# Window attention, three-period pipeline: transposed scores, values' products and projection moved to other places of the period

**Profiler page.** The page is one execution under the profiler, slowest core; times in us unless marked ns, Lnnn a source line. Parts: engine busy times, 40 slices in busy tenths (PEclk is TensorE's granted clock), DMA queues, the critical chain, the costliest instruction groups (busy, mean ns, idle before and its releaser), DMA issues. The chain is left out here.

```text
span 8924.6 us, 169622 instructions
## 1 busy us (share of the span) xinstructions
PE 7841.7 (88%) x49333; PEld 3835.7 (43%) x49333; DVE 6046.0 (68%) x12076; ACT 4969.3 (56%) x7652; POOL 2028.6 (23%) x2821
## 2 busy tenths in 40 slices
PE   2997999999999999999698889998787899979998
PEld 0334555555555555555222225554222344434444
DVE  6336777777777777777444436665444788868887
ACT  2994777777777777777467752222111344434443
POOL 0002344444444444443333322221000000000000
PEclk9998999999999999999899989999888899989999
DMA  7673333333333333332599979999999221112211
GB/s 270 199 209 93 106 109 119 121 108 108 107 120 121 109 108 107 120 117 86 148 276 287 290 238 302 307 310 277 286 283 272 62 56 45 47 50 56 56 52 33
DMA packets 1122688, 1376.94 MB, mean 154 GB/s; under 512 B 122498, under 2 KB 930626, under 8 KB 1103810
## 3 DMA queue, kind: packets, MB, share of 16 engines
q1 hardware_dynamic: 855424, 1149.91, 43.7%
q0 software_dynamic: 30672, 110.12, 4.7%
q10 hardware_dynamic: 236530, 116.22, 4.4%
HBM read 605.70 MB, written 483.26 MB: 122 GB/s over the span
## 5 line engine op out<-in xcount | busy, mean ns | idle before, releaser
L659 DVE TENSOR_REDUCE at_mx<-at_psS 128x2 f32<-128x512 f32 x2888 | 1890.7, 685 | 111.4 <-PE at_psS L484 40.4
L582 ACT ACTIVATE at_pr<-at_psT 128x1024 f32<-128x1024 f32 x1444 | 1440.2, 1025 | 468.1 <-PE at_psT L494 468.0
L484 PE MATMUL at_psS<-at_ks,at_qs 96*128 96x256 bf16 x5776 | 1002.0, 275 | 47.0 <-DVE at_mx L659 3.2
L494 PE MATMUL at_psT<-at_qs,at_ks 98*128 98x256 bf16 x5776 | 875.6, 274 | 42.4 <-DMA at_qs<-at_nmt 41.8
L1204 PE MATMUL cv_ps<-cv_hin,cv_band 128*128 128x390 f32 x2304 | 773.8, 495 | 80.3 <-POOL cv_band L1192 70.4
L506 PE MATMUL at_psO<-at_pr,at_vs 128*32 128x256 f32 x11552 | 774.7, 386 | 2.1 <-ACT at_pr L582 2.1
L1242 DVE TENSOR_TENSOR cv_z<-cv_d,cv_hin 64x1152 f32<-64x1152 f32 x384 | 549.7, 1432 | 294.5 <-ACT cv_d L1221 288.5
L484 PEld LDWEIGHTS at_psS<-at_ks,at_qs 96*128 96x128 bf16 x5776 | 481.8, 98 | 551.8 <-DVE at_mx L659 428.6
L1327 PE MATMUL ct_ps<-ct_zin,ct_w 96*96 96x512 f32 x1024 | 565.8, 716 | 168.5 <-DVE ct_out L1356 138.0
L1632 ACT ACTIVATE cl_fsq<-cl_ps_p 128x512 f32<-128x512 f32 x512 | 303.6, 593 | 693.5 <-PE cl_ps_p L1505 693.4
L494 PEld LDWEIGHTS at_psT<-at_qs,at_ks 98*128 98x128 bf16 x5776 | 529.7, 97 | 264.7 <-issue 203.1
(11 more groups left out here) (216 smaller groups left out, 13328.6 us busy)
## 6 DMA issues: line engine op xcount, KB each, us to landing
at_qs<-at_parts SPq DMA_DIRECT2D x2166, 64.0 KB, 2.5
at_ks<-at_parts SPq DMA_DIRECT2D x2166, 64.0 KB, 2.5
cv_hin<-hidden SPq DMA_DIRECT2D x192, 594.0 KB, 5.5
hidden_sum<-cv_z ACTq DMA_DIRECT2D x192, 576.0 KB, 6.9
ct_zin<-hidden_sum SPq DMA_DIRECT2D x126, 768.0 KB, 14.9
hidden<-ex_hida SPq DMA_DIRECT2D x72, 1056.0 KB, 5.7
at_ys<-y_normed POOLq DMA_DIRECT2D x152, 384.0 KB, 5.4
stats_xin<-x SPq DMA_DIRECT2D x24, 2048.0 KB, 7.2
```

The lines of the kernel that those rows point to most:

```text
L484: mm = nc.tensor.matmul(psS[:, u % 2, (h % 2) * TOK:(h % 2 + 1) * TOK], qs[0:KQ, m, h, b * TOK + nt * P:b * TOK + nt * P + P], ks[0:KQ, m, ...
L494: mm = nc.tensor.matmul(psT[:, u % 2, h % 2, kt * TOK:(kt + 1) * TOK], ks[0:KM, m, h, b * TOK + kt * P:b * TOK + kt * P + P], qs[0:KM, m, ...
L582: nc.scalar.activation(pr[:, u].rearrange("p h k n -> p h (k n)"), psT[:, u % 2, :, :], ACT.Exp).then_inc(t_exp, 1)
L659: nc.vector.tensor_reduce(mx[:, 2 * hp:2 * hp + 2, b * 2 + nt], psS[:, u % 2, :].rearrange("p (h k) -> p h k", h=2), AX.X, ALU.max).then_i ...
```

**Timings so far.**

| | before |
|---|---|
| time, median of 3 (lowest to highest), us | 8907.05 (8905.11 to 8909.07) |
| profiled execution: time, span, us | 8926.16, 8924.6 |
| busy over the span: PE, DVE, ACT, POOL | 88%, 68%, 56%, 23% |
| inside attention, 2000 to 3500 us: PE, DVE, ACT, POOL busy us | 1399.24, 1161.93, 1095.15, 649.44 |
| granted TensorE clock in that stretch, share of full | 1.00 |
| periods in that stretch (transposes at L521) | 153 |

**Task.**

```python
tok = crop.transpose(0, 2, 3, 4, 5, 1).reshape(b * n, ps * ps, c)
y = _layernorm(tok, norm1_w, norm1_b)
q = (y @ wq).reshape(b * n, ps * ps, HEADS, hd_q).transpose(0, 2, 1, 3)
k = (y @ wk).reshape(b * n, ps * ps, HEADS, hd_q).transpose(0, 2, 1, 3)
v = (y @ wv).reshape(b * n, ps * ps, HEADS, hd_v).transpose(0, 2, 1, 3)
scores = jnp.einsum('bhnd,bhmd->bhnm', q, k) / jnp.sqrt(jnp.float32(hd_q))
attn = jax.nn.softmax(scores, axis=-1)
out = jnp.einsum('bhnm,bhmd->bhnd', attn, v)
out = out.transpose(0, 2, 1, 3).reshape(b * n, ps * ps, c)
tok = out @ wproj + tok
...
acc = acc.at[:, :, row_idx[:, None, :, None], col_idx[None, :, None, :]].add(crop)
x2 = acc * fh[None, None, :, None] * fw[None, None, None, :]
```

**Patch.** A period now alternates units of scores with other work on TensorE. In the old order a pair's four transposed units all stood in the period after its scores; now units 0 and 1 stand at that period's end, and units 2 and 3 at the front of the one after. The values' products of image 0 move to that later period too, and the projection to the middle of the third period after the pair's scores. The order in psM becomes transpose, query and key, projection, values. ScalarE and VectorE are reordered to match: the logarithm, the reciprocal's exponential and the multiplication of a pair's output come at the front of a period, and the spread of its row sums at the end of the one before. GpSimd gathers six pairs behind instead of five. The pipelines of the three engines get a third trailing period. No instruction of the steady period is added or removed.

```diff
--- before.py
+++ after.py
@@ -511,65 +511,66 @@
 
             def step(t, m, has):
                 n, l, o = (m + 2) % U, (m - 1) % U, (m - 2) % U
+
+                def scores(u):
+                    if has(t):
+                        s_unit(t, m, u)
+
+                if has(t):
+                    pe.wait_ge(stacked[m], stack_count(t, m, U) * NST)
+                scores(0)
+                if has(t - 2):
+                    t_unit(t - 2, o, 2)
+                scores(1)
                 if has(t - 1):
-
                     if has(t + 1):
                         after(pe, v_sb, 1, t + 1, 1)
-                    if has(t - 3):
-                        after(pe, p_sb, 1, t - 3, 1)
+                    if has(t - 4):
+                        after(pe, p_sb, 1, t - 4, 1)
                     after(pe, nm2, 1, t - 1, 1)
                     nc.tensor.transpose(psM[0:2 * HEADS * B * 2, 0:P // 2].bitcast(BF16),
                                         nmx[:].rearrange("p a h g -> p (a h g)"), identb[:]).then_inc(nmt_mm, 1)
-                if has(t):
-                    pe.wait_ge(stacked[m], stack_count(t, m, U) * NST)
-                    s_unit(t, m, 0)
-                    s_unit(t, m, 1)
+                if has(t - 2):
+                    t_unit(t - 2, o, 3)
+                scores(2)
                 if has(t + 2):
                     after(pe, staged, 1, t + 2, 1)
                     after(pe, nmt_sb, 1, t)
                     if isinstance(t, int) and t <= 0:
                         after(pe, v_sb, 1, t + 2)
                     nc.tensor.matmul(psM[:], wqk[:], xw[:, n % 2, :], start=True, stop=True).then_inc(qk_mm, 1)
-                if has(t):
-                    s_unit(t, m, 2)
+                scores(3)
+                if has(t - 2):
+                    pv(t - 2, o, 0)
+                scores(4)
+                if has(t - 3):
+                    after(pe, o_n, 1, t - 3, 1)
+                    if has(t + 2):
+                        after(pe, qk_hi, 1, t + 2, 1)
+                        after(pe, qk_rest, 1, t + 2, 1)
+                    else:
+                        after(pe, nmt_sb, 1, min(t, NP))
+                    nc.tensor.matmul(psM[0:C, :], wp[:], rcp[:], start=True, stop=True).then_inc(p_mm, 1)
+                scores(5)
                 if has(t - 2):
                     pv(t - 2, o, 1)
-                if has(t):
-                    s_unit(t, m, 3)
-                if has(t):
-                    s_unit(t, m, 4)
+                scores(6)
                 if has(t - 1):
                     pe.wait_ge(maxrow[l], stack_count(t - 1, l, U) * 16)
                     t_unit(t - 1, l, 0)
-                if has(t):
-                    s_unit(t, m, 5)
                 if has(t + 2):
                     after(pe, qk_hi, 1, t + 2, 1)
                     after(pe, qk_rest, 1, t + 2, 1)
+                    if has(t - 3):
+                        after(pe, p_sb, 1, t - 3, 1)
                     for g in range(4):
                         mm = nc.tensor.matmul(psM[:, g * P:(g + 1) * P], xw[:, n % 2, g * P:(g + 1) * P],
                                               wv[:].rearrange("c h v -> c (h v)"), start=True, stop=True)
                     mm.then_inc(v_mm, 1)
+                scores(7)
                 if has(t - 1):
                     t_unit(t - 1, l, 1)
-                if has(t):
-                    s_unit(t, m, 6)
-                if has(t - 1):
-                    t_unit(t - 1, l, 2)
-                if has(t):
-                    s_unit(t, m, 7)
-                if has(t - 2):
-                    after(pe, o_n, 1, t - 2, 1)
-                    if has(t + 2):
-                        after(pe, v_sb, 1, t + 2, 1)
-                    else:
-                        after(pe, nmt_sb, 1, min(t, NP))
-                    nc.tensor.matmul(psM[0:C, :], wp[:], rcp[:], start=True, stop=True).then_inc(p_mm, 1)
-                if has(t - 1):
-                    pv(t - 1, l, 0)
-                if has(t - 1):
-                    t_unit(t - 1, l, 3)
-            pipeline(pe, NP, U, 2, 2, step)
+            pipeline(pe, NP, U, 2, 3, step)
 
         @block.scalar
         def _(act):
@@ -584,40 +585,41 @@
 
             def step(t, m, has):
                 n, l = (m + 2) % U, (m - 1) % U
+                if has(t - 2):
+                    exp(t - 2, 1)
+                if has(t - 3):
+                    after(act, spread, 1, t - 3, 1)
+                    nc.scalar.activation(rcp[:], rcp[:], ACT.Ln).then_inc(d_ln, 1)
                 if has(t - 1):
                     after(act, nmt_sb, 1, t - 1, 1)
                     nc.scalar.dma_start(qs[KQ:KM, l, :, :], nmt[:, :]).then_inc(maxrow[l], 16)
+                if has(t - 3):
+                    after(act, d_ln, 1, t - 3, 1)
+                    nc.scalar.activation(rcp[:], rcp[:], ACT.Exp, scale=-1.0).then_inc(d_rcp, 1)
                 if has(t + 2):
                     after(act, qk_mm, 1, t + 2, 1)
                     if has(t):
 
                         act.wait_ge(stacked[m], stack_count(t, m, U) * NST)
                     nc.scalar.copy(parts[:, n % 2, 0, :], psM[:]).then_inc(qk_hi, 1)
+                if has(t - 2):
+                    exp(t - 2, 2)
+                    exp(t - 2, 3)
+                if has(t - 3):
+                    after(act, p_mm, 1, t - 3, 1)
+                    after(act, acc, 2, t - 3)
+                    nc.scalar.copy(pw[:], psM[0:C, :]).then_inc(p_sb, 1)
                 if has(t - 2):
                     after(act, pv_mm, 2, t - 2, 2)
                     after(act, o_n, 1, t - 2)
                     nc.scalar.copy(os_[:], psO[:]).then_inc(o_sb, 1)
                 if has(t - 1):
                     exp(t - 1, 0)
-                if has(t - 2):
-                    after(act, spread, 1, t - 2, 1)
-                    nc.scalar.activation(rcp[:], rcp[:], ACT.Ln).then_inc(d_ln, 1)
-                    after(act, d_ln, 1, t - 2, 1)
-                    nc.scalar.activation(rcp[:], rcp[:], ACT.Exp, scale=-1.0).then_inc(d_rcp, 1)
                 if has(t + 2):
                     after(act, v_mm, 1, t + 2, 1)
                     after(act, pv_mm, 2, t - 1)
                     nc.scalar.copy(vs[:, n].rearrange("p g v -> p (g v)"), psM[:]).then_inc(v_sb, 1)
-                if has(t - 1):
-                    exp(t - 1, 1)
-                    exp(t - 1, 2)
-                if has(t - 2):
-                    after(act, p_mm, 1, t - 2, 1)
-                    after(act, acc, 2, t - 2)
-                    nc.scalar.copy(pw[:], psM[0:C, :]).then_inc(p_sb, 1)
-                if has(t - 1):
-                    exp(t - 1, 3)
-            pipeline(act, NP, U, 2, 2, step)
+            pipeline(act, NP, U, 2, 3, step)
 
         @block.vector
         def _(dve):
@@ -661,35 +663,32 @@
 
             def step(t, m, has):
                 n = (m + 2) % U
+                if has(t):
+                    reduce(t, 0)
                 if has(t - 1):
                     after(dve, nmt_mm, 1, t - 1, 1)
                     if has(t - 2):
                         dve.wait_ge(maxrow[(m - 2) % U], stack_count(t - 2, (m - 2) % U, U) * 16)
                     nc.vector.tensor_copy(nmt[:], psM[0:2 * HEADS * B * 2, 0:P // 2].bitcast(BF16)).then_inc(nmt_sb, 1)
                 if has(t):
-                    reduce(t, 0)
-                if has(t):
                     reduce(t, 1)
                     reduce(t, 2)
+                if has(t - 3):
+                    after(dve, d_rcp, 1, t - 3, 1)
+                    nc.vector.tensor_tensor(rcp[:], os_[:], rcp[:], ALU.mult).then_inc(o_n, 1)
                 if has(t + 2):
                     after(dve, qk_hi, 1, t + 2, 1)
                     after(dve, qk_lo, 1, t + 2)
                     nc.vector.tensor_tensor(rest[:], psM[:], parts[:, n % 2, 0, :], ALU.subtract).then_inc(qk_rest, 1)
                 if has(t):
-                    reduce(t, 3)
+                    for u in range(3, 7):
+                        reduce(t, u)
                 if has(t - 2):
                     after(dve, o_sb, 1, t - 2, 1)
                     after(dve, p_mm, 1, t - 2)
                     dve.nop().then_inc(e.passed, 1)
                     nc.vector.stream_shuffle(rcp[:], os_[:], [DV] * VW).then_inc(spread, 1)
                 if has(t):
-                    reduce(t, 4)
-                    reduce(t, 5)
-                if has(t - 2):
-                    after(dve, d_rcp, 1, t - 2, 1)
-                    nc.vector.tensor_tensor(rcp[:], os_[:], rcp[:], ALU.mult).then_inc(o_n, 1)
-                if has(t):
-                    reduce(t, 6)
                     reduce(t, 7)
                     after(dve, s_max, 8, t, 8)
                     after(dve, nmt_mm, 1, t)
@@ -697,12 +696,12 @@
                     after(dve, nm1, 1, t, 1)
                     nc.vector.scalar_tensor_tensor(out=nmx[:, 1], in0=mx[:], scalar=-1.0, in1=nmx[:, 0],
```

(4 more changed lines are left out.)

**Predicted.** TensorE was taken as the bound, with only its waits to win: 0.35 + 0.3 - 0.3 = 0.35 us a period, 126 us over 361 periods, less about 10 us at strip ends, giving 8790 us, range 8670 to 8890 us.

**After the run.** The edit saved 2.3% of the run time.

| | before | after |
|---|---|---|
| median, us (lowest to highest, runs) | 8908.06 (8905.11 to 8935.47, 4) | 8715.81 (8697.22 to 8723.95, 4) |
| ratio to before (95% interval) | | 0.9767 (0.9743 to 0.9792) |
| span of the profiled execution, us | 8924.6 | 8711.1 |
| first to last transpose of attention, us | 738.9 to 4276.3: 3537.4 | 737.2 to 4054.6: 3317.4 |
| periods in 2000 to 3500 us | 153 | 163 |

The kernel got faster by 2.3%. In the profiled executions attention is 220.0 us shorter; the other stages together are 6.5 us longer. The regular period is the distance between the transposes of two neighbouring pairs that occurs most: 9.60 us before, 9.03 us after.

The account below looks back on a forecast made before the run.

Parts of the forecast that it names:

- 0.35 us won before the projection: On TensorE, the projection's 0.45 us wait a period for the divided output mostly goes, with 0.1 us left.
- 0.3 us given back where transposed unit 3 waits for unit 1's exponential: New TensorE wait for the bank that exponential frees: 1.75 us with hops against about 1.45 us of work.
- The scores' term: On TensorE, scores alternated with other work should stop waiting for VectorE's maxima; 0.3 us a period counted as won.
- The two waits: TensorE's waits before the projection and before the scores, added as gains of 0.35 and 0.3 us a period.
- Deferring the projection: Product early in the following period, projection in its middle: most of its 0.45 us wait for the division goes.
- the four uses of psM: Handed through ScalarE or VectorE in order, their chain outgrows the period; 0.25 us more gives 9000 us; slower: chance 0.13.
- ScalarE, with more than 2 us of idle in a period: ScalarE was claimed not to become the bound, given that idle time, though it also spends time issuing a DMA.
- The ends of strips: Work feeding query and key sits later in the period, so slack there shrinks; about 10 us lost.

**Why the time fell, and what the prediction had right and wrong.**

**The main cause.** The old period of 9.60 us was set by a trip between engines: transposed unit 0 on TensorE, its exponential, the logarithm and the reciprocal of another pair's row sums on ScalarE, the multiplication on VectorE, and back to the projection: 3.71 us, in which TensorE had about 2.9 us of work. The change moves the logarithm, the reciprocal and the multiplication to the front of the next period, and defers whatever needs the exponentials soon. The trips that are left still hold TensorE up, but by less, about 0.43 us a period instead of 0.84; the regular period is 9.03 us. Two runs on these two operations of ScalarE show it. In the changed kernel, putting only the logarithm and the reciprocal back between the first exponential and the copy of the values made the period 10.01 us and the time 9039.71 us, 1.2% above the kernel before: more than the whole gain was lost. And with the kernel before changed so that the projection takes the undivided output and unit 5 of the scores stands behind the values' matmuls (9.41 us a period), leaving the same two operations out gave 8.69 us: 0.72 us for 1.25 us of work, on an engine that had been busy 76% of the time.

**The direction and the range were right.** 8790 us was forecast, with 8670 to 8890 us; 8715.81 us was measured. TensorE was the engine whose waits had to go, at an unchanged clock of 1.00.

**The gain was forecast too small: 0.35 us a period for 0.57.** The forecast was 0.35 us won before the projection, 0.3 us won before the scores and 0.3 us given back where transposed unit 3 waits for unit 1's exponential. From start to start the three came out nearly so. The projection's wait was 0.54 us and not 0.45, and 0.19 us of it were left and not 0.1: 0.35 us won. Unit 5's wait of 0.30 us is gone. Unit 3 comes 1.72 us after unit 1, for 1.75 forecast, where TensorE has 1.48 us of work, for 1.45: 0.24 us given back. That makes 0.41 us. The other 0.16 us of the 0.57 had no term. They lie between neighbours on TensorE: the next instruction starts 0.91 us after the projection (2558.09 to 2559.00), where it was 1.03 (2509.40 to 2510.43) and, behind the same neighbour but with no wait, 0.95 in the run without logarithm and reciprocal (2550.83 to 2551.78); and it starts 0.45 us after transposed unit 3 (2554.78 to 2555.23), where it was 0.54 (2511.43 to 2511.97), against 0.09 us more where a second unit of scores now stands ahead of the values' products. No run tried the neighbours by themselves, so why these distances differ is open.

**The scores' term was read from the wrong row.** The waits of the scores' weight loads for VectorE's maxima, 181.7 us in 153 periods, were to vanish. They stayed, at 175.2 us in 163. The 0.3 us counted for them came true through unit 5 alone, so that its size was right is in part luck.

**The two waits were summed as separate gains; they were one.** The forecast added 0.35 us for the projection and 0.3 us for the scores as though each could be had alone. With the scores' unit moved behind the values' matmuls and nothing else changed, the kernel took 8914.51 us against 8923.07 (ratio 0.9998, 0.9973 to 1.0024): the projection waited 0.72 us a period in place of 0.45. Feeding the undivided output to the projection, so that it needs no division, won 0.19 us a period and 1.6% (0.9778 to 0.9901), not 0.35 us or more, since the copy of the values stood behind the same two operations of ScalarE. That the two terms came near the truth as a sum is because the whole change removes the trip behind both.

**Deferring the projection was taken as the step that wins.** Done alone, with the transposed units and the products of image 0 in their old places and the projection in the middle of the period, it made the kernel slower: 9013.23 us, ratio 1.0105, 9.93 us a period. The projection then waited 0.5 us for the remainder of query and key to leave psM, the values 0.27 us for the projection's copy out of psM, and the products of image 0 waited 0.36 us for an exponential that stood behind the copy of these late values. The prediction named the four uses of psM, handed on through ScalarE and VectorE in strict order, as the way to a slower kernel; that is what this run has. The change, which places units 2 and 3 and those products a period later, keeps 0.19 us of it before the projection.

**That ScalarE, with more than 2 us of idle in a period, does not become the bound, was wrong as a rule.** It was no bound by its sum of work, but its order was the bound already. The Trainium skill, "Perfetto Trace Analysis", under "Identifying the Most-Contended Engine", warns that a busy share of TensorE is no good measure of how close it is to its limit. The trace agrees: TensorE was busy 1399.24 us of 1500, 93%, at a regular period of 9.60 us, and 8.69 us were possible in the run without those two operations. The same page of the Trainium skill, in that section, advises to optimize the most-contended engine first; read as the one with the highest share, that would have passed over ScalarE here. Its section "Optimization Strategy" tells one to look for the gaps of the engine in question and what ends them; that leads to the right trip. But a gap need not be worth its length: with the 0.30 us before unit 5 filled, the time stayed (ratio 0.9998).

**The ends of strips were forecast to lose 10 us; the time outside the regular period fell instead.** First to last transpose, less 360 regular periods, is 3537.4 - 3456.0 = 81.4 us before and 3317.4 - 3250.8 = 66.6 us after. The waits of transposed unit 0 for the DMA of its row of maxima went from 41.8 to 1.3 us over the stage; that DMA's issue now lies about 5.3 us ahead of unit 0 (2509.39 to 2514.74), where it was 2.8 us (2502.88 to 2505.69). The longer lead alone does not account for it: with the undivided output it stayed 2.8 us and such waits came to 0.8 us, and with the projection alone deferred it was 4.1 us (2593.17 to 2597.26) and they came to 25.3 us. Without logarithm and reciprocal they came to 44.7 us. What decides them is open. No run took the strips' loads away. The gather six behind instead of five was not tried by itself either.

**What to carry to other kernels.**

In a software pipeline follow each trip that leaves the busiest engine and comes back within one period, through the queues it stands in, and set its length against the work that the engine has in between; the longest excess sets the period, and waits along the same trip count once. An in-order engine with a quarter of its time idle can still be the one that binds: place what is not urgent behind what the busiest engine waits for next. Moving one consumer a period later need not help: here what it displaced lay on the next trip.

**What the runs showed of the hardware.**

At every fourth period, the edge of the loop's body of four, the period is longer, and by more in the kernel after: 9.47 us against 9.03, where it was 9.75 against 9.60. Over 86 edges that is 38 us against 13, so 25 us of the gain were given back. In the kernel after, VectorE takes the maxima of unit 0 right behind the negated maxima of the pair before, first in a regular period and then at an edge:

```profile
2554.20 0.17 DVE L697 SCALAR_TENSOR_TENSOR at_nmx<-at_mx,at_nmx 128x16 bf16<-128x16 f32 x1
2554.48 0.69 DVE L661 TENSOR_REDUCE at_mx<-at_psS 128x2 f32<-128x512 f32 x1
...
2562.53 0.39 PE L484 MATMUL at_psS<-at_ks,at_qs 96*128 96x256 bf16 x2
...
2563.23 0.17 DVE L697 SCALAR_TENSOR_TENSOR at_nmx<-at_mx,at_nmx 128x16 bf16<-128x16 f32 x1
2563.81 0.69 DVE L661 TENSOR_REDUCE at_mx<-at_psS 128x2 f32<-128x512 f32 x1 [0.41 <-PE at_psS L484]
2563.81 0.61 PE L494 MATMUL at_psT<-at_qs,at_ks 98*128 98x256 bf16 x4
...
2564.56 0.39 PE L484 MATMUL at_psS<-at_ks,at_qs 96*128 96x256 bf16 x2
```

Between the two VectorE stands idle 0.11 us in the regular period (2554.37 to 2554.48) and 0.41 us at the edge (2563.40 to 2563.81). The row puts this down to the scores, but those of unit 0 had started at 2562.53 and were through by 2562.92. Unit 2 of the scores, which needs these maxima done, then starts 0.75 us after transposed unit 3 instead of 0.45 us. That the loop's own branch costs VectorE this time fits the spacing of four; it was not tried.
